# Row-tiled fp32 products and a new order of work in the attention of a small audio tower

### Which function is being tuned?

```python
# x: (16, 4, 256)
a = einsum('bdl,od->blo', x, W1) + b1
for _ in range(8):
    up = relu(a + shift_r(up) @ W2.T + b2)
    down = relu(a + shift_l(down) @ W2.T + b2)
h = relu(x @ W3.T + b3 + shift_r(up) @ W4.T + b4 + shift_l(down) @ W4.T + b4)

n = layernorm(h)
queries, keys = n @ query[h], n @ key[h]            # 8 heads, 64 wide
kq = where(future, -inf, einsum('nbjd,nbkd->nbjk', keys, queries))
h = h + sum over heads of softmax(kq) @ (n @ value_in[h]) @ value_out[h]

n = layernorm(h)
p = softmax(n @ router_w.T); the two largest, divided by their sum -> combine
h = h + n + sum over experts e of combine[:, e] * (gelu(n @ w1[e] + b1[e]) @ w2[e] + b2[e])
```

### What does the change do?

`wg`, `wv`, `xs`, `g`, `ys`, `ysall` and the experts' first weights are held in fp32 and no longer split. The normalised rows are written twice side by side, so that their turned form stands on both halves of the 128 rows. Each product of `g`, values, scores and experts' first layer uses 64 rows, and two such products, one on each half, go into two banks. The mask product is in two pieces for each half. `g` holds an even head on one half and an odd one on the other. The banks of scores are used in pairs, and the pairs change place from step to step; so do the two banks of turned probabilities. `pt` exists twice. The order of work of each engine in `step` is new, and a sequence's scores, turns and values stand in other stages. Copies of turned rows, of the projection and of one half of the values move from ScalarE to VectorE, and `ysall` is filled by GpSimd. Five chunks instead of four stand in the last steps, the rest is unrolled.

```diff
-        xs = [sb(f"xs{q}", [P, L], F32R) for q in range(2)]
-        g_h = sb("g_h", [P, H, L], F32R)
-        g_l = sb("g_l", [P, H, L], F32R)
+        xs = [sb(f"xs{q}", [P, L]) for q in range(2)]
+        g = sb("g", [P, H // 2, L])
...
+        KEY_USE = {"s1": 0, "s0": 1, "g": 2, "v": 3, "s2": 4}
+        TURN_USE = {2: 0, 1: 1, 3: 2, 0: 3, "pv": 4, 4: 5, 5: 6}
+
+        def key_pair(q, use):
+            at = 2 * ((q + KEY_USE[use]) % 2)
+            return key_bank[at:at + 2]
+
+        def turning(q, use):
+            return prob_bank[(q + TURN_USE[use]) % 2]
...
# ScalarE, step
+                run(3, pT_copy, q, r, 2)
+                run(2, exp_sums, r, 4)
+                run(2, exp_sums, r, 5)
+                run(3, pT_copy, q, r, 3)
+                run(3, pT_copy, q, r, 0)
+                run(1, xs_copy, r)
+                run(2, exp_sums, q, 2)
+                run(2, exp_sums, q, 3)
+                run(2, exp_sums, q, 0)
+                run(2, exp_sums, q, 1)
...
+                run(1, g_copy, q)
...
+                run(2, pT_copy, q, q, 4)
+                run(2, pT_copy, q, q, 5)
...
+                run(1, v_copy, q, r)
...
+                run(4, combT_copy)
...
# VectorE
-            def g_low_part(b, t):
...
+            def proj_copy(b, q):
+                after(dve, pv_mm, b + 1)
+                after(dve, oT_mm, b)
+                v.tensor_copy(proj[:, :], turning(q, "pv")[:, 0:L]).then_inc(o_copied, 1)
+
+            def ys_copies(b):
+                after(dve, ys_mm, b + 1)
+                after(dve, ys_kept, b)
+                v.tensor_copy(ys[:, :], rout_bank[:, 0:L]).then_inc(ys_copied, 1)
...
# TensorE
-            def g_product(b, q, t):
-                after(pe, s_sum, exps_done(b - 1, t + 2))
-                for n in (2 * t, 2 * t + 1):
-                    o = key_bank[t][:, L * (n % 2):L * (n % 2) + L]
-                    mm(o, wg_high[:, n, :, :], xs[q][:, :], start=True, stop=False)
-                    last = mm(o, wg_low[:, n, :, :], xs[q][:, :], start=False, stop=True)
+            def g_product(b, q, r):
+
+                after(pe, xs_copied, b + 1)
+                for t in BANKS_OF[1]:
+                    after(pe, s_sum[t], exps_done(t) * b)
+                pair = key_pair(q, "g")
+                for j in range(2):
+                    for i in range(2):
+                        rows = slice(D * i, D * i + D)
+                        p = 2 * i + j
+                        last = mm(pair[i][:, L * j:L * j + L], wg[rows, P * p:P * p + P], xs[r][rows, :], start=True,
+                                  stop=True)
                 last.then_inc(g_mm, 1)
...
+            def score_product(b, q, r, j):
+
+                after(pe, g_act, 2 * b + 2)
+                if j == 1:
+                    after(pe, v_act, b + 1)
+                    after(pe, v_dve, b + 1)
+                if j == 0:
+                    for t in BANKS_OF[2]:
+                        after(pe, s_sum[t], exps_done(t) * (b + 1))
+                jb, nk, nh, n = blocks_of(2 * j)
+                pairs = slice(0, 4) if j == 0 else slice(2 * j - 2, 2 * j)
+                o = [bk[:, :].rearrange("p (h l) -> p h l", h=nh) for bk in key_pair(q, f"s{j}")]
+                half_rows = [slice(D * i, D * i + D) for i in range(2)]
+                for i in range(2):
+                    rows = half_rows[i]
+                    mm(o[i], xs[r][rows, P * jb:P * jb + P], g[rows, pairs, 0:nk], start=True, stop=False)
+                for c in range(2):
+                    for i in range(2):
+                        rows = half_rows[i]
+                        at = D + D * i
+                        last = mm(o[i][:, :, nk - P + D * c:nk], ident_bf[rows, at - D * c:at - D * c + P],
+                                  causal_bf[rows, 0:nh, at:at + P - D * c], start=False, stop=c == 1)
+                        if c == 1:
+                            last.then_inc(s_mm[2 * j + i], 1)
...
# TensorE, step
+                run(3, prob_turn, q, 2)
+                run(3, prob_turn, q, 1)
+                run(2, score_product, q, q, 1)
...
+                run(4, ys_turn)
...
+                run(3, prob_turn, q, 3)
+                run(1, xs_turn)
+                run(3, prob_turn, q, 0)
+                run(4, logits)
+                run(2, score_product, q, q, 0)
...
+                run(3, value_product, q, r, 0)
+                run(3, value_product, q, r, 1)
...
+                run(1, g_product, q, r)
...
+                run(2, prob_turn, q, 4)
+                run(3, out_turn)
+                run(2, prob_turn, q, 5)
...
+                run(1, v_product, q, r)
...
+                run(1, score_product, q, r, 2)
+                run(4, comb_turn, not on[3])
```

More of the change, by code:

```diff
@@ L78 @@
 M_AT, M_N = places(M_COLS)
-A_G, A_V, A_S = 4, 2, 6
+A_S = 6
+BANKS_OF = ((0, 1), (2, 3), (4, 5))
+SLOT_HEADS = (0, 2, 4, 6, 1, 3, 5, 7)
 GROUPS = 4
@@ L141, in audio_tower @@
         probs = sb("probs", [P, A_S, CH])
-        pt = sb("pt", [P, H, PT_W])
-        heads_w = pt[0:D, :, :].rearrange("p h w -> p (h w)")
+        pt = [sb(f"pt{q}", [P, H, PT_W]) for q in range(2)]
+        heads_w = pt[0][0:D, :, :].rearrange("p h w -> p (h w)")
         proj = sb("proj", [P, L])
@@ L256, in blocks_of, with score_bank, slots_of @@
         def blocks_of(t):
-            return (0, P, 4, 4 * t) if t < 2 else (1, L, 2, 2 * (t - 2))
+            return (0, P, 4, 4 * t) if t < 2 else (1, L, 2, 4 * (t % 2) + 2 * (t // 2 - 1))
+        KEY_USE = {"s1": 0, "s0": 1, "g": 2, "v": 3, "s2": 4}
[5 more added lines that the diff above has]
+            return prob_bank[(q + TURN_USE[use]) % 2]
+        def score_bank(q, t):
+            return key_pair(q, f"s{t // 2}")[t % 2]
+        def slots_of(tile, t):
+            jb = 0 if t < 2 else 1
+            if t < 2:
+                return tile[:, jb, :]
+            a = 2 * (t // 2 - 1)
+            return tile[:, jb, :].rearrange("p (o s) -> p o s", o=2)[:, :, a:a + 2]
         def pipeline(eng, step):
@@ L276, in chunks @@
         def chunks(eng, chunk):
-            with eng.Fori(EARLY, NCH) as k:
+            for k in range(EARLY, NCH + 1):
                 chunk(k)
-            chunk(NCH)
         seq2 = lambda c: slice(BPC * c, BPC * c + BPC)
@@ L416, in run @@
                         piece(s - stage, *args)
+                run(3, scale, 3)
+                run(3, scale, 0)
+                run(4, keep_ys)
+                run(4, base_rows)
+                run(2, scale, 5)
+                run(4, gap_exp)
                 run(2, scale, 4)
+                run(4, routing_rows)
                 run(0, rstd_first)
-                run(4, gap_exp)
+                run(2, scale, 2)
+                run(2, scale, 1)
                 run(3, rstd_second)
[L421 to L427, removed]
             pipeline(pool, step)
@@ L476, in _ @@
             act.wait_ge(wg_mm, 1)
-            for i in range(2):
-                a.activation(wg_high[:, :, i, :], prob_bank[0][:, :].rearrange("p (h d) -> p h d", h=H),
-                             ACT.Copy).then_inc(wg_h, 1)
+            a.activation(wg[:, :], prob_bank[0][:, :], ACT.Copy).then_inc(wg_copied, 1)
             mixed_part(0)
@@ L521, in moe_copy, with hidden, chunk_first, chunk_second @@
                 a.activation(moe, moe_bank[:, :], ACT.Copy).then_inc(moe_copied, 1)
+            def hidden(k, p):
+                after(act, up_mm, 4 * k + p + 1)
+                after(act, weighted, 4 * (k - 1) + p + 1)
+                a.activation(hid[:, p, :], up_bank[p % 2][:, :], ACT.Gelu, bias=cw("b1")[:, p:p + 1]).then_inc(gelued, 1)
+            def chunk_first(k):
+                hidden(k, 0)
+                hidden(k, 1)
+                if k > 0:
+                    moe_copy(k)
+            def chunk_second(k):
+                hidden(k, 2)
+                hidden(k, 3)
             def chunk(k):
-                if isinstance(k, int) and k == NCH:
+                if k == NCH:
                     moe_copy(k)
                     return
[L527 to L532, removed]
+                chunk_first(k)
+                chunk_second(k)
             def combT_copy(b):
@@ L558, in step @@
                 fill = isinstance(s, int) and s == 1
-                if isinstance(s, int) and s == B + 1:
-                    a.preload_act_table_set("gelu_and_others")
-                for t in range(A_G):
-                    run(1, g_high_part, t)
-                run(2, pT_copy, 0)
-                run(1, v_copy, r, 0)
-                run(2, pT_copy, 1)
-                run(1, v_copy, r, 1)
+                last = isinstance(s, int) and s > B
+                run(3, pT_copy, q, r, 2)
[8 more added lines that the diff above has]
+                run(2, exp_sums, q, 1)
+                if last and s == B + 1:
+                    a.preload_act_table_set("gelu_and_others")
+                    chunk_first(0)
+                run(1, g_copy, q)
```

(199 more changed lines are left out.)

331 lines of the change are left out of this document (113 added, 218 removed).

### What did one profiled run look like?

One profiled execution on the slowest core, in us unless ns is written; L12 is line 12 of the kernel. 1 busy time (PEld: TensorE's weight loads), 2 busy tenths in 40 slices (PEclk: granted clock), 3 DMA queues, 4 the chain that ended last, 5 costly groups with the idle time before them and its releaser, 6 DMA issues.

```text
span 369.2 us, 8183 instructions
## 1 busy us (share of the span) xinstructions
PE 342.4 (93%) x2240; PEld 214.7 (58%) x2256; DVE 268.8 (73%) x753; ACT 290.8 (79%) x873; POOL 183.9 (50%) x312
## 2 busy tenths in 40 slices
PE   3999879989999999999999999999999998899995
PEld 1311134656876767767677576676776765455452
DVE  3499963357679779797797887978879777366663
ACT  2488893589999988988989889898998996455552
POOL 3920001045765866758668586585865765311000
PEclk9699986599999999999999999999999999999999
DMA  6200000000000000000000000000000000000111
GB/s 166 90 2 0 2 2 0 2 0 2 0 4 1 2 1 3 2 1 1 0 0 0 0 0 0 0 0 0 0 0 0 3 0 0 2 15 19 26 27 30
DMA packets 5527, 3.70 MB, mean 10 GB/s; under 512 B 4800, under 2 KB 5056, under 8 KB 5440
## 3 DMA queue, kind: packets, MB, share of 16 engines
q1 hardware_dynamic: 4832, 3.22, 3.3%
q10 hardware_dynamic: 672, 0.20, 0.2%
HBM read 2.37 MB, written 1.05 MB: 9 GB/s over the span
## 4 chain that ended last, share of the span: by engine, by line
PE 46%; DVE 24%; ACT 13%; issue 10%; POOL 2%; DVEq 1%; DMA 1%; another core or an unknown queue 1%; ACTq 0%; POOLq 0%; SPq 0%
PE bank L948 12%; ACT probs L514 9%; PE bank L848 7%; DVE presum L620 7%; DVE g_l L639 5%; PE bank L972 4%; PE bank L920 3%; DVE negmax L660 2%; PE bank L958 2%; PE bank L963 2%; PE bank L858 2%; PE bank L921 2%; PE bank L959 2%; DVE yn L674 1%; PE bank L1030 1%
## 5 line engine op out<-in xcount | busy, mean ns | idle before, releaser
L514 ACT ACTIVATE probs<-bank,negmax 128x128 f32<-128x128 f32 (+1 forms) x256 | 105.4, 432 | 6.7 <-DVE negmax L660 6.7
L366 POOL TENSOR_TENSOR probs<-probs,rec 128x512 f32<-128x512 f32 x96 | 98.3, 1040 | 6.5 <-DVE rec L653 6.4
L660 DVE TENSOR_REDUCE negmax<-bank 128x2 f32<-128x512 f32 (+1 forms) x96 | 63.3, 673 | 8.5 <-remote 7.0
L251 ACT COPY pt<-bank 128x512 f32<-128x512 f32 x80 | 47.8, 600 | 11.8 <-PE bank L848 11.8
L848 PE MATMUL bank<-const_w,probs 128*128 128x128 f32 x384 | 54.7, 273 | 1.5 <-POOL probs L366 0.5
L514 ACT ACTIVATION_READ_ACCUMULATOR probs<-bank,negmax 128x1 f32 x256 | 55.8, 218 | 0.0
L920 PE MATMUL bank<-g_h,xs 128*128 128x512 f32 x96 | 48.2, 502 | 2.4 <-ACT probs L514 0.3
L848 PEld LDWEIGHTS bank<-const_w,probs 128*128 128x128 f32 x384 | 45.6, 141 | 6.7 <-issue 0.8
L948 PE MATMUL bank<-pt,vals 128*64 128x256 f32 (+1 forms) x512 | 48.2, 332 | 0.5 <-ACT pt L251 0.5
L639 DVE TENSOR_TENSOR g_l<-bank,g_h 128x512 fp32r<-128x512 f32 x64 | 41.6, 671 | 8.1 <-ACT g_h L493 8.0
L948 PEld LDWEIGHTS bank<-pt,vals 128*64 128x64 f32 x512 | 31.8, 136 | 15.3 <-issue 5.3
(11 more groups left out here) (129 smaller groups left out, 716.3 us busy)
## 6 DMA issues: line engine op xcount, KB each, us to landing
out<-presum SPq DMA_DIRECT2D x8, 128.0 KB, 2.0
const_w<-wconst SPq DMA_DIRECT2D x1, 842.0 KB, 7.6
pt<-wheads SPq DMA_DIRECT2D x1, 768.0 KB, 6.3
xrows<-xin SPq DMA_DIRECT2D x8, 64.0 KB, 2.0
wa<-wtok ACTq DMA_DIRECT2D x4, 16.0 KB, 2.2
tok_w<-wtok ACTq DMA_DIRECT2D x1, 64.0 KB, 2.2
tok_w<-wtok ACTq DMA_DIRECT2D x4, 8.0 KB, 2.2
tok_w<-wtok ACTq DMA_DIRECT2D x1, 32.0 KB, 7.8
```

Source lines behind the costliest of these rows:

```text
L251: return copy(pt[:, n:n + nh, cols], prob_bank[t % 2][:, :].rearrange("p (h l) -> p h l", h=nh))
L366: g.tensor_tensor(v, v, rec[:, jb, n:n + nh].unsqueeze(2).broadcast_to([P, nh, nk]), ALU.mult).then_inc(s_scaled, 1)
L514: a.activation(probs[:, t, nk * i:nk * i + nk], key_bank[(t + 2) % 4][:, nk * i:nk * i + nk], ACT.Exp, bias=negmax[:, jb, n + i:n + i + 1] ...
L660: v.tensor_reduce(o, src, AX.X, ALU.max, negate=True).then_inc(s_max, 1)
```

### What were the times without the change?

| what | value |
|---|---|
| time, median of 3 runs | 373.05 us (371.32 to 373.56) |
| the profiled execution | 370.99 us, its span 369.2 us |
| TensorE busy | 342.4 us, 93% |
| ScalarE busy | 290.8 us, 79% |
| VectorE busy | 268.8 us, 73% |
| GpSimd busy | 183.9 us, 50% |
| copy of queries to `g_h`, 128x512, ScalarE, line 493 | x64, 593 ns each |
| subtraction into `g_l`, 128x512, VectorE, line 639 | x64, 671 ns each |
| exponentials of the scores, ScalarE, line 514 | x256, 432 ns each |
| their sums read out, ScalarE, line 514 | x256, 218 ns each |
| multiplication by 1/sum, GpSimd, line 366 | x96, 1040 ns each |

### Did it help?

Faster: a run takes 6.6% less time than it did.

The changed kernel takes 349.01 us, median of 10 runs (344.78 to 357.32); the kernel before, run beside it, 373.15 us, median of 10 (367.58 to 373.97): 24 us less. The ratio is 0.934, with a 95% interval of 0.926 to 0.941. The profiled execution of the changed kernel took 355.54 us, its span 353.7 us.

What follows compares the result with a forecast made beforehand. The prediction took attention to be bound by TensorE, almost without holes. From 373 us it took 18 for attention and 2 for split weights, and added 2 for the drain: 355 us, range 343 to 366.

Steps and rivals of the forecast that it cites:

- TensorE bounds attention, so its work is what counts: Attention: TensorE is busy 17.59 of 18 us, so only TensorE work taken out, or new holes in it, moves the end.
- About 1.1 us less an element: Attention, TensorE's 15.14 us per batch element: queries and logits together save about 1.1 us, 18 us over 16 elements.
- The queries: Attention, TensorE: 16 query products costing 2.1 us become two pairs of 256 columns, an estimated 1.2 us; 0.9 us saved.
- The scores: Attention, TensorE: six score tiles at 4.2 us become three pairs, 3.4 us, plus mask products; again 4.2 us, nothing saved.
- the token stage: Nearest price for the paired fp32 products: four fp32 quadrants of 512 columns, two rows side by side, every 1.14 us.
- Values: Attention, TensorE: the value products become one pair, about 1.1 us an element, unchanged.
- the logits: Attention, TensorE: the logits lose two small products, 0.2 us an element.
- The two terms of 2 us: Split weights ahead of attention go, 2 us less; the deeper pipeline gives about 2 us back in the drain.
- Other engines don't matter as both move further below TensorE: Attention: ScalarE loses copies, about 3 us an element; VectorE loses four 0.67 us subtractions, gains three copies; both further below TensorE.
- The way to the other side: Score pairs hold two of four banks; TensorE waits about 1.9 us an element, step 16 us, end 387 us; slower: 0.07.
- Expert chunks: no gain: Expert chunks: two one-pass products are traded for one paired one, with no gain.

### Why was the prediction right, and which term was mis-sized?

The main cause, outright: the new kernel's step for one sequence is 13.53 us instead of 15.14, 1.61 us shorter, because TensorE, which was 98% busy in that part and still is, has less to do: 13.11 us of work in a step instead of 14.73, by starts and without idle time. The shorter products gain only together with the new arrangement of the work. With the paired products alone in the old order TensorE's work fell only to 13.88 us, its idle time in a step rose from 0.41 to 1.61 us, and the kernel took 382.1 us, slower than before, with a step of 15.49 us. So about half of the work saved, 0.85 us, came with the products alone, and the other 0.77 us only with the rest of the change: turns of the probabilities 0.32, logits 0.18, probabilities times values 0.15, values 0.10, and small differences the rest. Which part of the change brings these isn't shown.

Times 16 the step's gain is 25.8 us, against 24.1 us measured (373.15 to 349.01), but that near match is partly luck. The first steps gain less (0.6 and 1.1 us, from one turn of the projected rows to the next), the last ones hold more of the experts' work than before, and an expert chunk became longer. From the first turn of the projected rows to the end the profiled executions differ by 21.1 us (96.34 to 369.2 us before, 101.94 to 353.7 after). Up to that turn the clock, at half for 17.1 us before the change and 30.7 after around there, decides more than the change: with only the order within the pairs changed and the clock at half for 13.7 us the turn came at 95.46 us.

**TensorE bounds attention, so its work is what counts.** Right for the changed kernel. With its products of queries and values all put on one half of the rows, so that no two run side by side, the queries took 1.92 us instead of 1.07, TensorE was busy 60.00 of 60 us, the step was 14.59 us and the kernel took 370.9 us. In the old order it isn't enough: there less work gave a longer step.

**About 1.1 us less an element.** This is the term that was mis-sized; it measured 1.61. The queries were right: 1.01 us saved, 0.9 forecast. The scores were forecast to save nothing, because a pair was priced by the token stage, where four quadrants take 1.14 us; a pair of two products takes 0.86 to 0.96 us (197.80 to 198.66 in the profile after), and the six tiles with the waits behind them went from 4.48 to 4.11 us. Values (0.16 us), small turns and logits (0.16) and probabilities times values (0.15) were the rest, less 0.25 us more in the turns of the probabilities. Of these the forecast had only 0.2 us, for the logits. The two terms of 2 us, less for the split weights and more for the deeper pipeline, cancel in the forecast, and no run measures either by itself.

**Other engines don't matter as both move further below TensorE.** Half right. ScalarE's work in a step fell by 2.4 us, about 3 forecast, but VectorE, at 82% of the step before, stands at 86% now. The copies moved off ScalarE were treated as free and worth nothing; with the three copies back on ScalarE the step was 14.18 us, 0.65 us longer, and the profiled execution 13 us, with the clock at half for as long in both. ScalarE was then busy 140.0 of 160 us, not full. What costs is that the copy of the projected rows stands behind exponentials in its list and TensorE waits 0.61 us for it. In the old order with paired products the relief of ScalarE gave nothing: 378.6 us, step 15.50. The Trainium skill, TensorEngine Tiling (Array Packing), section Performance Considerations, says that tiling speeds up TensorE but not the emptying of PSUM, and to use both ScalarE and VectorE for that. The 0.65 us agree with it in the new order; the step of 15.50 us in the old order, 15.49 with the copies on ScalarE, doesn't.

**The way to the other side.** As what could make the kernel slower the forecast named a wait of 1.9 us an element, as a score pair holds two banks until both tiles' exponentials are done, and 387 us. That wait is real: it is what the paired products meet in the old order, where TensorE idles 1.6 us a step, 1.23 of it for exponentials ahead of the last score pair, and the kernel took 382.1 us. In the changed kernel it doesn't appear. There the pair of the two tiles with four heads each is followed by 5.1 us of other TensorE work (its mask ends and values times probabilities begin at 205.31; its banks are next written a step after 196.84, at 210.37): probabilities times values, the next queries in the other bank pair, and turns. The eight exponentials with their sums, of which the last is shown here, end at 209.77 us, 0.6 us ahead of that:

```profile
209.31 0.37 ACT L524 ACTIVATE probs<-bank,negmax 128x128 f32<-128x128 f32 x1
209.56 0.21 ACT L524 ACTIVATION_READ_ACCUMULATOR probs<-bank,negmax 128x1 f32 x1
```

With the last score pair moved behind half of the value products in the old order, its wait vanished, but 0.70 us of waiting for a turned tile came instead, and the step was 15.10 us, 374.4 us in all.

What stays open: the new order, the second `pt`, the changing bank pairs and the unsplit router and experts are one bundle here. The runs show that pairing without the bundle loses, and that relief of ScalarE alone isn't the missing part; they don't say which piece of the bundle is worth how much, nor what the new order would give without the paired products.

**Expert chunks: no gain.** Forecast as no change, and slightly optimistic. A chunk of 512 tokens at the end took 5.82 us before (339.50 to 345.32) and takes 6.28 us now (335.30 to 341.58): the pair of fp32 products takes 1.06 us where two first-layer products took about 1.0, the turn at the chunk's end with its wait 0.59 us instead of 0.42, and the rest lies in the products and waits between. For eight such chunks that would be an estimated 3.7 us given back.

### What carries over to other kernels?

Taking work off the fullest engine pays only if the banks it writes come free in time. When two products are joined to a pair, ask how many drains the pair must wait for at once, and put enough of the engine's other work between the pair and the next use of its banks; look for that distance in the timeline before and after. A copy on a short chain should stand on an engine whose list has nothing long in front of it, even if a fuller engine's total has room.

### What did the runs show of the hardware that was not expected?

**The list's order doesn't hold across row halves.** With both query products of the lower half listed ahead of both of the upper, the eight records still started two by two, 13 ns apart, and all took 1.07 us. Starts of the records in that run, us:

```
201.696 201.709 | 202.016 202.029 | 202.232 202.245 | 202.448 202.461
```

With queries and values on one half, a score product listed behind the values, on the upper half, started at 206.52, ahead of the last record of the values at 206.95. The Trainium skill, TensorE: Matmul & The Clock Gate, section Part 3: Packing small matmuls, has matmuls start and end strictly in the order of the program; the starts of the eight query records differ from that, and the measurement decides. The Trainium skill, TensorEngine Tiling (Array Packing), section Tiling Modes, says that different tiles can run in parallel, and there the starts agree.

**Half of the clock for up to 31 us.** Windows around the begin of attention, with the busy us of TensorE, its weight loads, VectorE, ScalarE and GpSimd, then the granted clock, DMA share and GB/s, first of the kernel after:

```profile
47.00:50.00 3.00, 0.92 (x10) 0.24 (x3) 2.90 (x6) 2.71 (x6) 0.12 (x1) 1.00 0.01 3
50.00:56.00 6.00, 6.00 (x44) 3.62 (x43) 2.51 (x5) 5.48 (x11) 0.00 (x0) 0.61 0.01 1
56.00:62.00 6.00, 6.00 (x27) 4.04 (x26) 1.46 (x7) 0.78 (x3) 0.92 (x2) 0.50 0.00 0
74.00:80.00 6.00, 5.52 (x18) 1.84 (x20) 0.67 (x1) 1.82 (x5) 0.00 (x0) 0.50 0.00 0
80.00:86.00 6.00, 4.61 (x24) 1.89 (x25) 2.66 (x6) 2.75 (x11) 0.76 (x1) 0.83 0.00 0
```

then of the run with only the order within the pairs changed:

```profile
47.00:50.00 3.00, 1.09 (x8) 0.21 (x8) 2.90 (x6) 2.60 (x5) 0.12 (x1) 1.00 0.01 3
62.00:68.00 6.00, 5.10 (x34) 2.38 (x32) 1.68 (x8) 2.44 (x8) 1.08 (x3) 0.90 0.00 0
68.00:74.00 6.00, 5.52 (x34) 2.12 (x32) 0.69 (x1) 3.27 (x8) 0.00 (x0) 1.00 0.01 3
80.00:86.00 6.00, 5.55 (x25) 3.81 (x27) 3.49 (x10) 5.64 (x23) 4.19 (x6) 0.72 0.00 0
```

In the first, the granted clock is 0.50, the 1.2 GHz level, from 51.3 to 82.0 us. It fell shortly after an idle time of TensorE of 2.08 us, which ended at 49.79, and stayed there although TensorE was busy 6.00 of 6 us from 56 to 62 us and 5.52 of 6 from 74 to 80. In the second, whose steps are the same, the same idle time is 2.22 us and the clock falls at 53.0 us, but it is full again by 63 us and at half once more only from 80.3 to 83.7 us. Why one execution stays low so much longer stays open. The spans are 353.7 and 347.4 us, and the 6.3 us between them are there by the first turn of the projected rows (101.94 and 95.46 us).
